# Vision tower layer on one core: the second batch's recurrence moves into the first batch's FFN

## Chip, cores and metric

One NeuronCore of one Trainium2 chip. The metric is the device time of one execution in microseconds (us); the number for a kernel is the median of several runs. Engines are called TensorE (PE in the profile, PEld its weight loads, PEq its sequencer), VectorE (DVE), ScalarE (ACT), GpSimd (POOL) and SyncE (SP, which issues plain DMAs here).

## What is computed

Four batches of 1024 tokens with 256 channels go through three parts, each with its residual. Cut to what matters (`_layernorm` has no gain or shift of its own):

```python
# x: (4, 1, 1024, 256)
h = tok(x)                        # tanh(x @ W1 + b1) @ W2, softmax over the axis of length 1, weights x
h = h + attn(layernorm(h))        # RWKV block
h = h + ffn(layernorm(h))         # routed attention

# attn:
xn = layer_norm(x); xx = token_shift(xn)
k, v = mix(xn, xx, att_mix_k) @ Wk.T, mix(xn, xx, att_mix_v) @ Wv.T
sr = sigmoid(mix(xn, xx, att_mix_r) @ Wr.T)
x = x + (sr * wkv(time_decay, time_first, k, v)) @ Wo.T      # wkv: a scan over the 1024 tokens
xn2 = layer_norm(x); xx2 = token_shift(xn2)
kf = square(relu(mix(xn2, xx2, ffn_mix_k) @ Wk_ffn.T))       # 1024 wide
x = x + sigmoid(mix(xn2, xx2, ffn_mix_r) @ Wr_ffn.T) * (kf @ Wv_ffn.T)

# ffn: the 512 tokens with the largest gate, 16 heads of 16
gate = sigmoid(t @ Wg); idx = top_k(gate, 512)
o = softmax(q k^T / 4) v @ Wo, of the kept tokens only
out = zeros; out[idx] = o * gate[idx]
```

## The kernel before

Each engine has its own instruction stream, written out by hand, and semaphores tie the streams together. Tokens lie on partitions in 8 tiles of 128, or channels on partitions in 2 halves of 128 with 1024 tokens along them. The order is that of laps (`LAPS`): `iteration(b, a, c, n)` does batch b's recurrence, output and FFN, the scores of batch a = b - 1, the attention of batch c = b - 2, and the preparation of batch n = b + 1. A role outside 0 to 3 is None and its instructions are left out. So lap 0 has no a and c, lap 1 has no c. A `tail` finishes batch 3's attention.

The steps of a lap, by their names in all streams:

- `wkv(b, d, steps)` (L1239): the recurrence, on DVE, for channel half d. Step 0 is a scan for the running exponent (L1252), 1 to 5 make the arguments of four exps, ScalarE does these (`wkv_exp`, L925), 7 multiplies by v, 8 and 9 are the two scans (L1283, L1286), 10 to 15 numerator and denominator, 16 the product with the inverse that ScalarE makes by Ln and Exp (`inverse_den`, L930). Step 4 waits for v, step 8 of d = 0 for r.
- `output` (TensorE L580) multiplies by Wo in four pieces, `norm2_add`, `norm2_stats`, `norm2_shift` (DVE) and `norm2` (TensorE transposes L502, ScalarE L888) make the second norm, `mix2`, `mix2_r` (DVE L1339, L1351) the shifted mixes.
- `hidden(b, f)` (TensorE L603, ScalarE L952 and L954): 16 blocks of the FFN's first product, eight for each half q of the tokens. `ffn_gate` (L593), `hidden_products(b, n)` (L615) the second product in four parts, `ffn(b, n)` (DVE L1360 to L1364) adds it up. `router`, `router_scales`, `router_logits`, `gates` (DVE) make the gate of each token.
- `gate_rows` lays the gates out along rows, `rank` (DVE L1406 to L1413) and `rank_counts` (TensorE L551) count for each token how many gates are larger, RANK (L1417) is the result. `scatter` (POOL L432) stores each kept row at its rank, SP's `kept` loads them back (L360).
- For batch a: `kept` (TensorE transposes L627), `own_values` (L646), `query_key` (L636), `qk_low` (DVE), `stack` (L660), `query_scores` (TensorE L671) 32 times with `maxima` (DVE L1428) behind each, `maxima_rows` and `max_low` after 16 and 32 of them.
- For batch n: `turn_x`, `tanh_layer`, `energies`, `pooling`, `pooled`, `norm_scales`, `norm_tokens`, `norm`, `mix`, and the projections k, v, r in four pieces each (`project`, L569; ScalarE L919 and L917).

PSUM is handed out by two rings: `banks` of three, `pairs` of two. `claim` makes TensorE wait until the entry as many places back was emptied by its reader (`bank_emptied`: `("kv", i)` by `ffn`'s first operation, `("hid", i)` by the Relu, `("x2", i)` by `norm2_add`).

The recurrence uses XN (mixed r, then the two scans), MB (E1, E2), EB (e1b, e2b), PP, V2, VR (v and r) and KB (k, then the result). The FFN of the same batch uses XN, MA, MB, EB, V2 and VR again. The attention's QS, KS, OT, AT and PR hold nothing before batch 0's rows are kept; only PR's first part receives the stacking constants.

## Time and profile before

| | us |
|---|---|
| median of 3 runs | 1027.21 (1026.74 to 1028.08) |
| the profiled run: its own time | 1026.18 |
| its span in the trace | 1024.2 |
| TensorE busy | 793.2 (77%) |
| DVE busy | 613.2 (60%) |
| ScalarE busy | 406.4 (40%) |
| GpSimd busy | 108.5 (11%) |
| granted TensorE clock, mean | 0.865 |

Times are counted from the start of the span. The rows of slices cut the span into 40 equal parts of 25.6 us, each digit a busy share in tenths. The granted clock is a share of TensorE's full speed: 1.0 is its level of 2.4 GHz, 0.50 that of 1.2 GHz, and what lies between is a stretch with both. An idle time stands in brackets behind the instruction that ended it, with the engine and line that released it.

### The profile page before, as it was taken

The numbers are of one execution on the slowest core, as the hardware profiler recorded it, in microseconds if no ns is written. First come the engines' busy times: TensorE is split into PE (matmuls) and PEld (weight loads), VectorE is DVE, ScalarE is ACT, GpSimd is POOL, SyncE is SP. The second block draws the span as 40 slices with busy tenths as digits, with TensorE's granted clock in tenths as the row PEclk, the third lists the DMA queues.
The fourth block names the chain that finished last, engine by engine and source line by source line (L and its number), as shares of the span: only waits on it lengthen the run. The fifth ranks groups of instructions, "written<-read, shape, count | busy, mean of one in ns | idle before, by whom it ended". The sixth has DMA issues, their size and how long they took to land.

```text
span 1024.2 us, 9449 instructions
## 1 busy us (share of the span) xinstructions
PE 793.2 (77%) x3428; PEld 428.8 (42%) x3428; DVE 613.2 (60%) x1082; ACT 406.4 (40%) x527; POOL 108.5 (11%) x103
## 2 busy tenths in 40 slices
PE   4550899950789888868889888778889967896884
PEld 2220476620536535313546545324546452352223
DVE  1688606789745678786714778796625853108511
ACT  1142234232263222585443222684441306640381
POOL 0100001041000010400020010400020003020002
PEclk9685899985799989977999989967999987995598
DMA  8000000011000000100010000000010000010001
GB/s 293 0 0 1 0 1 21 31 44 29 1 1 1 21 4 24 55 9 0 22 21 1 24 0 24 18 4 0 21 21 1 24 23 22 21 21 3 0 4 20
DMA packets 19804, 21.23 MB, mean 21 GB/s; under 512 B 4269, under 2 KB 17319, under 8 KB 19504
## 3 DMA queue, kind: packets, MB, share of 16 engines
q1 hardware_dynamic: 15920, 16.42, 5.0%
q0 software_dynamic: 3840, 4.22, 2.4%
q8 instruction: 28, 0.46, 0.2%
q14 instruction: 16, 0.13, 0.0%
HBM read 11.96 MB, written 10.78 MB: 22 GB/s over the span
## 4 chain that ended last, share of the span: by engine, by line
PE 51%; DVE 25%; ACT 11%; issue 9%; DMA 2%; POOL 1%; SPq 0%; DVEq 0%; POOLq 0%; ACTq 0%
PE PA L615 10%; PE PA L603 8%; PE PA L569 6%; DVE NM L1428 5%; PE PO L708 4%; PE PA L580 3%; PE PA L593 3%; PE PC L671 3%; PE PC L739 2%; PE PC L636 2%; PE PC L691 2%; ACT PR L999 2%; DVE STATS L1151 2%; PE PC L519 2%; PE PA L646 1%
## 5 line engine op out<-in xcount | busy, mean ns | idle before, releaser
L1428 DVE TENSOR_REDUCE NM<-PC 128x2 f32<-128x1024 f32 x128 | 151.1, 1217 | 146.4 <-PE PC L671 146.4
L603 PE MATMUL PA<-MA,WKF 128*128 128x512 f32 x256 | 134.0, 658 | 0.6 <-DVE MA L1351 0.6
L615 PE MATMUL PA<-WVF,VR 128*128 128x256 f32 x512 | 116.0, 382 | 0.0
L615 PEld LDWEIGHTS PA<-WVF,VR 128*128 128x128 f32 x512 | 95.8, 190 | 20.1 <-issue 8.0
L580 PE MATMUL PA<-WO,KB 128*128 128x256 f32 x128 | 38.3, 467 | 76.2 <-DVE KB L1311 76.2
L691 PE MATMUL PC<-QS,KS 64*128 64x512 f32 x256 | 68.8, 570 | 34.3 <-ACT PR L999 15.1
L671 PE MATMUL PC<-KS,QS 64*128 64x512 f32 x256 | 68.7, 560 | 32.4 <-DVE NM L1428 20.2
L418 POOL TENSOR_TENSOR RS<-VE,HALF 128x4 f32<-128x4 f32 x16 | 16.3, 1020 | 572.1 <-DVE VE L1371 347.6
L952 ACT ACTIVATE V<-PA 128x512 f32<-128x512 f32 x64 | 38.2, 597 | 92.3 <-PE PA L603 92.3
L999 ACT ACTIVATE PR<-PC 128x1024 f32<-128x1024 f32 x64 | 62.3, 1028 | 28.0 <-PE PC L691 27.8
L603 PEld LDWEIGHTS PA<-MA,WKF 128*128 128x128 f32 x256 | 48.7, 205 | 56.8 <-issue 53.4
L691 PEld LDWEIGHTS PC<-QS,KS 64*128 64x128 f32 x256 | 26.6, 218 | 109.6 <-ACT PR L999 51.3
L580 PEld LDWEIGHTS PA<-WO,KB 128*128 128x128 f32 x128 | 29.9, 240 | 87.9 <-issue 48.6
L671 PEld LDWEIGHTS PC<-KS,QS 64*128 64x128 f32 x256 | 25.7, 211 | 91.8 <-DVE NM L1428 49.6
L414 POOL TENSOR_TENSOR HOLD<-HALF 128x1 f32<-128x1 f32 x25 | 17.3, 694 | 267.9 <-ACT EE L1015 193.0
L888 ACT ACTIVATE XN<-PA,VEC 128x512 f32<-128x512 f32 x32 | 23.2, 776 | 54.1 <-PE PA L502 53.9
L708 PE MATMUL PO<-PR,VV 128*32 128x512 f32 x256 | 42.8, 745 | 1.6 <-DVE RANK L1417 0.8
L432 POOL DMA_INDIRECT kept_d<-KBT,RANK x32 | 42.1, 1314 | 9.0 <-issue 9.0
L708 PE MATMUL PO<-AT,VV 128*32 128x512 f32 x128 | 40.4, 714 | 1.2 <-ACT SEL L999 1.2
L954 ACT ACTIVATE VR<-V 128x512 f32<-128x512 f32 x64 | 40.3, 630 | 2.0
L708 PE MATMUL PO<-SEL,VV 128*32 128x512 f32 x128 | 40.3, 714 | 0.0
L1440 DVE RECIPROCAL RSUM<-PC 128x32 f32<-128x32 f32 x8 | 2.6, 340 | 57.8 <-PE PC L719 57.8
(167 smaller groups left out, 1317.4 us busy)
## 6 DMA issues: line engine op xcount, KB each, us to landing
HXS<-in_x SPq DMA_DIRECT2D x4, 1024.0 KB, 5.3
out_tokens<-XA SPq DMA_DIRECT2D x8, 512.0 KB, 3.0
SEL<-kept_d SPq DMA_DIRECT2D x4, 512.0 KB, 3.6
WKF<-in_w_kf SPq DMA_DIRECT2D x1, 1024.0 KB, 7.1
WVF<-in_w_vf SPq DMA_DIRECT2D x1, 1024.0 KB, 9.3
WK<-in_w_k SPq DMA_DIRECT2D x2, 256.0 KB, 6.8
WV<-in_w_v SPq DMA_DIRECT2D x2, 256.0 KB, 7.0
WO<-in_w_o SPq DMA_DIRECT2D x1, 512.0 KB, 10.0
```

The lines of the kernel that those rows point to most:

```text
L432: pool.indirect_dma_start(out=kept_d, out_offset=bass.IndirectOffsetOnAxis(ap=RANK[:, t:t + 1], axis=0), in_=KBT[:, t, :], in_offset=None, ...
L569: m = pe.matmul(dst, w[:, c, P * d:P * d + P], src[:, c, TQ * q:TQ * q + TQ], start=c == 0, stop=c == CH - 1)
L580: m = pe.matmul(dst[:, C * j:C * j + C], KB[:, d, P * t:P * t + P], WO[:, d, :], start=d == 0, stop=d == CH - 1)
L603: m = pe.matmul(dst, WKF[:, c, P * block:P * block + P], MA[:, c, TQ * q:TQ * q + TQ], start=c == 0, stop=c == CH - 1)
L615: m = pe.matmul(dst[:, C * j:C * j + C], HID[:, f, P * t:P * t + P], WVF[:, f, :], start=f == 0, stop=f == NF - 1)
L671: m = pe.matmul(dst[:, r, :], QS[64 * r:64 * r + 64, j, P * t:P * t + P], KS[64 * r:64 * r + 64, j, :], start=True, stop=True)
L691: m = pe.matmul(dst[:, i, :], KS[64 * i:64 * i + 64, j, P * t:P * t + P], QS[64 * i:64 * i + 64, j, :], start=True, stop=True)
L708: m = pe.matmul(PO[32 * i:32 * i + 32, :], VV[:, t, 4 * g + i, :], probs[:, i % 2, :], start=t == 0, stop=t == KT - 1, tile_position=(0, 3 ...
L952: act.activation(tmp, src, ACT.Relu).then_inc(s_relu[0], 1)
L954: act.activation(HID[:, f % NF, :], tmp, ACT.Square).then_inc(s_hid[0], 1)
L999: act.activation(SLOTS[(2 * step + n) % 4], src, ACT.Exp, scale=0.25).then_inc(s_p[0], 1)
L1428: dve.tensor_reduce(NM[:, t, 2 * j:2 * j + 2], src, AX.X, ALU.max, negate=True).then_inc(s_nm[0], 1)
```

## The change

Batches 0 and 1 are prepared together in the prologue. Lap 0 is replaced by `opening(0, 1)`, which does batch 0's recurrence and FFN and, between them, the norm, mixes, projections and recurrence of batch 1. Lap 1 is replaced by `second(1, 0, 2)`, which begins with `output(1)` and holds the ranking and scattering of batch 0, the FFN of batch 1, the scores of batch 0 and the preparation of batch 2. Laps 2 and 3 and the tail keep their order; the last part of a lap gets a name, `border`. Batch 1's recurrence has buffers of its own over the attention's tensors, chosen by functions of the batch. `mix` is split into `differ` and `mix_k`, `rank` into `rank` with a range and `rank_out`. Cut to its core, with short statements put on one line and the engine named ahead of its part (QF and KF lie over QS and KS):

```diff
+        with nc.sbuf_tensor("QF", [P, 2 * CH * T], F32) as QF:
+        with nc.sbuf_tensor("KF", [P, 2 * CH * T], F32) as KF:
...
+        XN1 = pairs_of(KF[:, 0:CH * (T + 1)])
+        PP1 = KF[:, CH * (T + 1):CH * (T + 1) + T + 1]
+        MB1 = pairs_of(OT[:, :, :].rearrange("p g n -> p (g n)"))
+        EB1 = pairs_of(PR[:, :, :, :].rearrange("p s i n -> p (s i n)"))
+        V21 = AT[:, :, :].rearrange("p c n -> p (c n)")
+        VAL1, REC1 = pairs_of(QF[:, 0:CH * T]), pairs_of(QF[:, CH * T:2 * CH * T])
...
 SP
             def iteration(b, a, c, n):
-                if n is not None:
+                if n is not None and n > 1:
                     load_x(n)
...
             for buf, src in FIRST[1:]:
                 sp.dma_start(buf[:], src).then_inc(s_w0[0], 16)
+            load_x(1)
             for buf, src in LOADS:
...
 POOL
+            def opening(b, n):
+                second_norm(b, 0); second_norm(b, 1); third_norm(b, 0); third_norm(b, 1)
+                second_norm(n, 0); second_norm(n, 1); scatter(b, 0); scatter(b, 1)
...
             first_norm(0)
-            for lap in LAPS:
+            first_norm(1)
+            opening(0, 1)
+            for lap in LAPS[1:]:
                 iteration(*lap)
...
 TensorE
+            def opening(b, n):
+                norm(b)
+                eng.wait_ge(s_w[0], ALL_LOADED)
+                project(b, "k"); project(b, "v"); project(b, "r")
+                norm(n)
+                output(b)
+                project(n, "k", range(2))
+                norm2(b, 0)
+                project(n, "k", range(2, 4))
+                norm2(b, 1)
+                hidden(b, 0); hidden(b, 1)
+                project(n, "v", range(2))
+                hidden(b, 2); hidden(b, 3)
+                project(n, "v", range(2, 4))
+                hidden(b, 4); hidden(b, 5)
+                project(n, "r", range(2))
+                hidden(b, 6); hidden(b, 7)
+                project(n, "r", range(2, 4))
+                for i in range(4): ffn_gate(b, i)
+                hidden_products(b, 0, None, ()); hidden_products(b, 1, None, ())
+                for f in range(8, 16): hidden(b, f)
+                hidden_products(b, 2, None, ()); hidden_products(b, 3, None, ())
+
+            def second(b, a, n):
+                output(b, range(3))
+                gate_rows(a)
+                output(b, range(3, 4))
+                rank_clear(a)
+                norm2(b, 0)
+                rank_counts(a, 0); rank_counts(a, 1)
+                norm2(b, 1)
+                for s in range(2, 5): rank_counts(a, s)
+                hidden(b, 0); hidden(b, 1)
+                for s in range(5, NT): rank_counts(a, s)
+                for f in range(2, 8): hidden(b, f)
+                for i in range(4): ffn_gate(b, i)
+                kept(a)
+                own_values(a, 0); own_values(a, 1)
+                hidden_products(b, 0, None, ())
+                query_key(a, 0); query_key(a, 1)
+                turn_x(n)
+                eng.wait_ge(s_stk[0], 1)
+                stack(a, 0); stack(a, 1)
+                hidden_products(b, 1, a, (0, 1))
+                tanh_layer(n)
+                stack(a, 2); stack(a, 3)
+                some_scores(a, 2, 6)
+                energies(n)
+                for f in range(8, 16):
+                    some_scores(a, 2 * f - 10, 2 * f - 8)
+                    hidden(b, f)
+                maxima_rows(a, 0)
+                hidden_products(b, 2, a, (22, 23))
+                some_scores(a, 24, 27)
+                norm(n)
+                hidden_products(b, 3, a, (27, 28))
+                some_scores(a, 29, 32)
+                project(n, "k")
+                maxima_rows(a, 1)
+                border(b, a, n)
...
 ScalarE
+            def opening(b, n):
...
+                hidden(b, 4); hidden(b, 5)
+                wkv_exp(n, 0, 0); wkv_exp(n, 0, 1)
+                for i in range(2):
+                    project(n, "r", range(i, i + 1)); wkv_exp(n, 0, 2 + i)
+                hidden(b, 6); hidden(b, 7)
+                project(n, "r", range(2, 4))
+                for i in range(4): ffn_gate(b, i)
+                act.preload_act_table_set("natural_log_exp_and_others")
+                inverse_den(n, 0)
+                wkv_exp(n, 1, 0); wkv_exp(n, 1, 1)
+                hidden(b, 8)
+                wkv_exp(n, 1, 2); wkv_exp(n, 1, 3)
+                for f in range(9, 13): hidden(b, f)
+                inverse_den(n, 1)
+                for f in range(13, 16): hidden(b, f)
+                act.preload_act_table_set("exp_and_others")
+                gate_exp(b)
...
 DVE
+            def opening(b, n):
+                wkv(b, 0, range(4)); norm_scales(n); norm_tokens(n); wkv(b, 0, (4, 5))
+                residual(b)
+                wkv(b, 0, range(7, 16)); wkv(b, 1, range(4)); wkv(b, 0, (16,)); wkv(b, 1, (4, 5))
+                differ(n)
+                wkv(b, 1, range(7, 17))
+                mix_k(n)
+                norm2_add(b, 0); norm2_add(b, 1); norm2_stats(b, 0)
+                norm2_add(b, 2); norm2_add(b, 3); norm2_shift(b, 0)
+                norm2_stats(b, 1); norm2_shift(b, 1)
+                mix2(b, 0); mix2(b, 1); mix_v(n); mix_r(n); mix2_r(b)
...
+                wkv(n, 0, range(6)); wkv(n, 0, range(7, 16))
+                wkv(n, 1, range(4)); wkv(n, 0, (16,)); wkv(n, 1, (4, 5))
+                ffn(b, 0)
+                wkv(n, 1, range(7, 10))
+                ffn(b, 1)
+                wkv(n, 1, range(10, 16))
+                router(b, 0)
+                wkv(n, 1, (16,))
+                router_scales(b, 0); router_logits(b, 0)
+                ffn(b, 2); ffn(b, 3)
+                router(b, 1); router_scales(b, 1); router_logits(b, 1); gates(b)
+
+            def second(b, a, n):
+                residual(b)
+                norm2_add(b, 0); norm2_add(b, 1); norm2_stats(b, 0)
+                norm2_add(b, 2); norm2_add(b, 3); norm2_shift(b, 0); norm2_stats(b, 1)
+                rank(a, range(2)); norm2_shift(b, 1); rank(a, range(2, 5))
+                mix2(b, 0)
+                rank(a, range(5, NT)); rank_out(a)
+                mix2(b, 1); mix2_r(b)
+                ffn(b, 0)
+                qk_low(a, 0); qk_low(a, 1)
+                all_maxima(a, 0, 2); ffn(b, 1); all_maxima(a, 2, 6)
+                pooling(n); router(b, 0); all_maxima(a, 6, 8)
+                pooled(n, range(4)); all_maxima(a, 8, 10)
+                router_scales(b, 0); all_maxima(a, 10, 12)
+                pooled(n, range(4, 8)); pooled_stats(n); all_maxima(a, 12, 16)
+                router_logits(b, 0); all_maxima(a, 16, 18)
+                norm_scales(n); norm_tokens(n); all_maxima(a, 18, 22)
+                max_low(a, 0); all_maxima(a, 22, 24); ffn(b, 2)
+                all_maxima(a, 24, 27); differ(n); mix_k(n)
+                all_maxima(a, 27, 29); ffn(b, 3); all_maxima(a, 29, 32)
+                border(b, a, n)
...
             pooled_stats(0)
+            pooling(1)
             norm_scales(0)
             norm_tokens(0)
-            mix(0)
+            pooled(1, range(4))
+            differ(0)
+            mix_k(0)
             mix_v(0)
             mix_r(0)
-            for lap in LAPS:
+            pooled(1, range(4, 8))
+            pooled_stats(1)
+            opening(0, 1)
+            second(1, 0, 2)
+            for lap in LAPS[2:]:
                 iteration(*lap)
```

## Rows read from the trace of the kernel before

**Rows 1.** Page, part 2: TensorE and its granted clock in 40 slices.
```profile
PE   4550899950789888868889888778889967896884
PEclk9685899985799989977999989967999987995598
```

**Rows 2.** Windows: stretch and length, PE, PEld, DVE, ACT, POOL busy, PEclk, DMA share, GB/s.
```profile
216.40:262.70 46.30, 4.73 (x10) 1.77 (x10) 44.71 (x42) 16.00 (x16) 16.34 (x10) 0.59 0.08 23
...
286.60:349.60 63.00, 58.64 (x243) 34.43 (x241) 30.80 (x32) 23.95 (x32) 0.00 (x0) 0.97 0.00 1
349.60:378.70 29.10, 22.86 (x53) 8.47 (x53) 26.75 (x82) 9.27 (x16) 3.91 (x2) 0.88 0.07 21
...
406.40:422.80 16.40, 15.60 (x114) 8.00 (x113) 13.76 (x40) 8.49 (x13) 0.00 (x0) 0.99 0.19 64
```

**Rows 3.** Timeline of DVE, prologue to output of batch 0: start, length, what [idle before].
```profile
33.19 2.68 DVE L1159 TENSOR_SCALAR KB<-HXS,SCR,SHN 128x256 f32<-128x256 f32 x8
38.33 2.36 DVE L1225 TENSOR_TENSOR MA<-XN 128x1024 f32<-128x1024 f32 x2 [2.46 <-ACT XN L888]
...
52.30 2.29 DVE L1252 TENSOR_TENSOR_SCAN PP<-DECN,KB 128x1024 f32<-128x1024 f32 x1 [4.43 <-ACT KB L919]
...
59.17 1.28 DVE L1270 SCALAR_TENSOR_TENSOR EB<-PP,DECN 128x1024 f32<-128x1024 f32 x1 [1.93 <-ACT VR L919]
...
87.19 1.23 DVE L1277 TENSOR_TENSOR V<-EB,VR 128x1024 f32<-128x1024 f32 x1 [1.19 <-ACT EB L925]
...
104.18 0.69 DVE L1318 TENSOR_TENSOR XA<-XA,PA 128x512 f32<-128x512 f32 x1 [3.09 <-PE PA L580]
```

**Rows 4.** Timeline of TensorE: output and FFN of batch 0, k projection, q product.
```profile
101.15 8.67 PE L580 MATMUL PA<-WO,KB 128*128 128x256 f32 x30 [16.27 <-DVE KB L1311]
...
118.68 15.70 PE L603 MATMUL PA<-MA,WKF 128*128 128x512 f32 x32 [0.62 <-DVE MA L1351]
...
142.86 7.07 PE L615 MATMUL PA<-WVF,VR 128*128 128x256 f32 x32
...
191.69 7.03 PE L569 MATMUL PA<-MB,WK 128*128 128x512 f32 x16
...
278.83 3.60 PE L636 MATMUL PC<-AT,WQ 128*128 128x512 f32 x8
```

**Rows 5.** Timeline of DVE: batch 1's recurrence, its scans.
```profile
216.49 2.28 DVE L1252 TENSOR_TENSOR_SCAN PP<-DECN,KB 128x1024 f32<-128x1024 f32 x1
...
227.61 2.28 DVE L1283 TENSOR_TENSOR_SCAN XN<-EB 128x1024 f32<-128x1024 f32 x1
...
239.03 2.29 DVE L1252 TENSOR_TENSOR_SCAN PP<-DECN,KB 128x1024 f32<-128x1024 f32 x1
```

**Rows 6.** Timeline of DVE: batch 0's `ffn(3)` and its gates.
```profile
191.89 0.69 DVE L1360 SCALAR_TENSOR_TENSOR PP<-PP,PA 128x512 f32<-128x512 f32 x1 [1.14 <-PE PA L615]
...
205.01 0.20 DVE L1392 RECIPROCAL GC<-ZP 128x8 f32<-128x8 f32 x1
```

**Rows 7.** Timelines of POOL and SP after RANK; last, the page's part 6: landing.
```profile
216.65 2.11 POOL L414 TENSOR_TENSOR HOLD<-HALF 128x1 f32<-128x1 f32 x1 [19.60 <-DVE RANK L1417]
...
228.85 1.84 POOL L432 DMA_INDIRECT kept_d<-KBT,RANK  x1 [0.30 <-issue]
...
433.95 0.98 POOL L432 DMA_INDIRECT kept_d<-KBT,RANK  x1 [0.30 <-issue]
...
236.51 0.37 SPq L360 DMA_DIRECT2D SEL<-kept_d  x1
...
SEL<-kept_d SPq DMA_DIRECT2D x4, 512.0 KB, 3.6
```

**Rows 8.** Timeline of DVE: three maxima in a row.
```profile
373.74 3.47 DVE L1428 TENSOR_REDUCE NM<-PC 128x2 f32<-128x1024 f32 x3
```

**Rows 9.** Timeline of TensorE, a hidden block after a wait; windows, the same place.
```profile
375.73 3.17 PE L603 MATMUL PA<-MA,WKF 128*128 128x512 f32 x4
...
375.00:378.00 3.00, 3.00 (x5) 1.46 (x6) 2.21 (x2) 0.00 (x0) 0.00 (x0) 0.50 0.00 0
```

More of the change, by code:

```diff
@@ L822, in iteration, with border @@
                     project(n, "k")
+                border(b, a, n)
+                if a is not None and n is None:
+                    attend(a, range(2, 16))
+                    finish(a)
+            def border(b, a, n):
+                if n is not None:
                     project(n, "v", range(3))
@@ L1125, in _ @@
             tanh_layer(0)
+            x_turned(1, range(1))
             energies(0)
[L1127 to L1136 removed]
+            x_turned(1, range(1, 2))
+            tanh_layer(1)
+            energies(1)
+            opening(0, 1)
+            second(1, 0, 2)
+            for lap in LAPS[2:]:
                 iteration(*lap)
@@ new lines, in second @@
+            def second(b, a, n):
+                residual(b)
+                norm2_add(b, 0)
+                norm2_add(b, 1)
+                norm2_stats(b, 0)
+                norm2_add(b, 2)
+                norm2_add(b, 3)
+                norm2_shift(b, 0)
+                norm2_stats(b, 1)
+                rank(a, range(2))
+                norm2_shift(b, 1)
+                rank(a, range(2, 5))
+                mix2(b, 0)
+                rank(a, range(5, NT))
+                rank_out(a)
+                mix2(b, 1)
+                mix2_r(b)
+                ffn(b, 0)
+                qk_low(a, 0)
+                qk_low(a, 1)
+                all_maxima(a, 0, 2)
+                ffn(b, 1)
+                all_maxima(a, 2, 6)
+                pooling(n)
+                router(b, 0)
+                all_maxima(a, 6, 8)
+                pooled(n, range(4))
+                all_maxima(a, 8, 10)
+                router_scales(b, 0)
+                all_maxima(a, 10, 12)
+                pooled(n, range(4, 8))
+                pooled_stats(n)
+                all_maxima(a, 12, 16)
+                router_logits(b, 0)
+                all_maxima(a, 16, 18)
+                norm_scales(n)
+                norm_tokens(n)
+                all_maxima(a, 18, 22)
+                max_low(a, 0)
+                all_maxima(a, 22, 24)
+                ffn(b, 2)
+                all_maxima(a, 24, 27)
+                differ(n)
+                mix_k(n)
+                all_maxima(a, 27, 29)
+                ffn(b, 3)
+                all_maxima(a, 29, 32)
+                border(b, a, n)
@@ L1459, in iteration, with border @@
+            def border(b, a, n):
+                router(b, 1)
+                if a is not None:
+                    max_low(a, 1)
+                router_scales(b, 1)
+                if n is not None:
+                    mix_v(n)
+                router_logits(b, 1)
+                if n is not None:
+                    mix_r(n)
+                gates(b)
+                rank(b)
+                rank_out(b)
             def iteration(b, a, c, n):
@@ L1515, in iteration @@
                 if n is not None:
-                    mix(n)
+                    differ(n)
+                    mix_k(n)
                 ffn(b, 3)
-                router(b, 1)
-                if a is not None:
-                    max_low(a, 1)
-                router_scales(b, 1)
-                if n is not None:
-                    mix_v(n)
-                router_logits(b, 1)
-                if n is not None:
-                    mix_r(n)
-                gates(b)
-                rank(b)
+                border(b, a, n)
                 if a is not None and n is None:
```

357 lines of the change are left out of this document (267 added, 90 removed).

## The prediction

> **What bounds the kernel now.** I read the page first: TensorE is busy for 793 of 1024 us, yet its row of slices dips in slices 1 to 4 and 9 to 10 [rows 1]. Then I cut the span into stages [rows 2]. The second lap begins with batch 1's recurrence, 46.3 us in which DVE is busy for 44.7 and TensorE for 4.7: batch 1 has no older attention to lay beside it. The rest of that lap is mixed: TensorE is 93% busy from 286.6 to 349.6, but from 349.6 to 378.7 DVE has 26.8 of 29.1 us and TensorE 22.9. Batch 0's FFN, in contrast, runs on TensorE without a gap [rows 4] while DVE has almost nothing to do. The change carries the DVE-only 46.3 us into that idle DVE time. Laps 2, 3 and the tail keep their order, so I work out only when the recurrence of batch 2 starts (422.8 us now [rows 2]) and move the rest rigidly. I work in the profiled run's time, 1026.2 us; the runs' median, 1027.2, is 1.0 more.
>
> **Prologue.** Batch 1's load moves ahead of the weights on SP's queue; the bytes in that queue are the same and all are in before the first projection. TensorE's transposes, tanh and energies of batch 1 fall into its wait for the pooling and normalising of batch 0. DVE gets the pooling while it waits for POOL, one half of `pooled` before `differ`, the other before the scan. A half is 2.8 us and the idle times there are 2.46 and 4.43 us [rows 3]; the last extra also holds 0.8 us of small operations, 3.6 in all. I take 0 (0 to 3 if batch 1's energies come late).
>
> **Recurrence of batch 0.** `norm_scales` and `norm_tokens` of batch 1 (0.4 + 2.7 us) go where DVE was idle for 1.93, of which the wait for the last r copy gives a part back: +0.8. `differ`, 2.36 us, goes where it was idle for 1.19: +1.2 [rows 3]. Batch 0's output then starts at 101.15 + 2.0 = 103.1. `mix_k` of batch 1 (2.5 us) lies in the 3.09 us before the first `norm2_add` [rows 3]. The four pieces of k projection (7.0 us in all, [rows 4]) go between output, transposes and FFN, where TensorE waits now; they push the transposes back, and `hidden(0,0)` starts near 120.9, against 118.68: in all +2.2.
>
> **Batch 0's FFN with batch 1's recurrence.** TensorE: a projection piece is a quarter of 7.03 us, 1.73 without the last drain, and a hidden block has the same four matmuls of 512 (eight took 15.70, the first of them cold); one `hidden_products`, and the four gates together, are 32 matmuls of 256, 6.9 [rows 4]. From 120.9, two hidden blocks, then 1.3 us waiting for `mix_v`, then 14 pieces (24.1), gates (6.9), two products (13.8) and two blocks (3.4): 173.8. DVE: `mix_v`, `mix_r`, `mix2_r` to 131.9, steps 0 to 5 with a wait for v to 139.2. Then ScalarE, strictly in its written order, gives the four exps only behind `hidden(b,5)` and r, by 145.8, and step 8 waits for the last r copy, 150.3. From step 8 to the next scan is 11.4 us and to the end of step 3 of the second half 4.9 more [rows 5]. With step 16, steps 4 and 5 and `ffn(0)`, DVE is at 172.4; the exps of the second half stand on ScalarE behind `hidden(b,8)` and are there at 175.4. Steps 7 to 9 take 5.6 us and `ffn(1)` follows, at 181.0. **Here is a new wait**: `hidden(b,10)` reuses the bank of product 1, which `ffn(1)` empties at 181.7, so TensorE stands for 7.9 us. After a pause it starts slowly: the four matmuls of a hidden block took 3.17 instead of 1.73 at a granted clock of 0.50 [rows 9], and the first eight of batch 0 lost 15.70 - 13.9 = 1.8; after 8 us I add 2.6. Six hidden blocks and two products (24.2) end at 208.5. `ffn(3)` to the gates is 13.3 us now, of which 4.9 are mixing that is no longer there [rows 6]: gates(0) are ready at 217.0, against 205.2. Batch 1's rwkv was ready long before, about 194.
>
> **The second lap.** Three output pieces run at once; gate rows and the fourth piece stand behind the gates. DVE does one thing after another: residual to 219.8, adds and statistics, shifts, ranks, mixing of the first half. The ranking of batch 0, eight tiles of about 1.05 us, stood ahead of the recurrence; now it is inside this chain, and TensorE is nearly idle from 213.8. `hidden(1,0)` starts near 236.6; now it starts at 286.6 [rows 2]. The lead is 50.0 us, its greatest. It is then used up:
> - *Kept rows.* RANK is out only at about 243.5. Now it takes 20.1 us from POOL's first operation after RANK (at 216.4) to SP's load, and 3.6 to landing [rows 7]. After lap 1 the same eight scatters came faster, by 3 to 4 us [rows 7]; DVE is nearly idle in the new place, so I take 16 + 3.6: rows in at 263.3, kept from 23.7 as the other bound. TensorE is through with hidden blocks and gates at 261: it waits 2.3 (up to 6).
> - *Order.* Transposes, own values, q and k (1.0, 3.4 and twice 3.4 us; q in [rows 4]) were done before `hidden(0)` and come after the gates now. From the rows' landing to `energies` (both products, stacks with their copies on ScalarE, turn, tanh) the chain is 48.0 us by the same durations.
> - *Maxima.* From there eight hidden blocks go with 16 score pairs: 20.8 us of TensorE. DVE has, beside the 16 maxima, pooling, router, pooled, scales, logits and norm. The present stretch 349.6 to 378.7 holds the same with 10 maxima and costs DVE 26.8 [rows 2]; six more at 3.47/3 = 1.16 [rows 8] make 33.7, less 0.6 for `max_low`, plus a little waiting: 34.0. DVE is the bound, and TensorE loses about 13 us.
> - *To the border.* Products 2 and 3, five more groups of maxima around `differ` and `mix_k`, the k projection: 33.7 us to its end. That is 263.3 + 48.0 + 34.0 + 33.7 = 379.0. The second `maxima_rows` now stands behind the k projection, so `max_low(1)` on DVE, and behind it `router_scales`, `mix_v`, logits and `mix_r`, wait some 4 us for it, and the v projection starts late. Gates(1) are ready 10.5 later, at 389.5.
>
> From gates to the next scan is 11.5 us (205.0 to 216.5, [rows 5, 6]), and three cold starts (after the kept rows, before the last scores, before v) cost 3.17 - 1.98 = 1.2 each, a block between two scores being 1.98: batch 2's scan starts near 389.5 + 11.5 + 3.6 = **404.6** instead of 422.8. **Sum: 50.0 - 31.8 = 18.2 us gained, 1008.0 profiled, median 1009.**
>
> **Two rules of the Trainium skill.** The scatters: an issue on POOL took 1.84 us beside the recurrence in lap 1 and 0.98 a lap later [rows 7]. The Trainium skill (SBUF — State Buffer, Who interferes with whom) says that a VectorE instruction with two SBUF inputs contends with a GpSimd instruction that reads SBUF, and one in a 2-port mode with any. By that rule the new place, beside `mix2` for some 5 us and then an idle VectorE, is the cheap one; both present places stand beside the recurrence, so the rows leave the cause open. The clock: by [rows 9] it stood at 0.50 after a short wait for DVE. The Trainium skill (TensorE: Matmul & The Clock Gate, HAM oscillation — how this bites in real kernels) says that bursts broken by waits can each begin at the low level; that is the slow rival below, which stands on rows of its own.
>
> **Rivals.**
> 1. *The lead stays whole.* If neither bank, kept rows nor maxima hold the second lap, it ends 50 us earlier: 977. For it: in the stretch from 286.6 to 349.6 TensorE is at 93% and DVE at 31 of 63 us, so work could be denser. Against: the same 32 maxima, 12 us of q, k and values, and the ranks must fit into a lap whose work starts later, and DVE is nearly full already where it mixes with the router. Half of it is thinkable: 993.
> 2. *Slower: a cold TensorE.* The new lap has more waits (213 to 237, the kept rows, the maxima, before v). At the low level, granted 0.50, a hidden block takes double. The TensorE-bound part of the new lap holds about 97 us of matmuls. If 19% of that is cold beyond what I counted, the 18 us are gone; that is the deciding point, a granted clock of about 0.84 over these stages where it is 0.97, 0.88 and 0.99 now [rows 2]. With a third cold it is +32 us: 1041. Against: the present lap waits too and keeps 0.88 or more.
> 3. *No change.* It does its move, but waits eat it within 2 us of the old time. That takes the upper bounds at once: prologue 3, kept rows 4, ScalarE's order another 5, cold starts 5. Then 1026.
> That the move does not happen at all I exclude: the new buffers are separate ones and nothing in the written order of the FFN waits for the attention.
>
> **How the numbers follow.** Forecast (998 to 1023): 0.76. Rival 1 at full, below 990: 0.08. Rival 2: 0.11. Rival 3: 0.05. The range 990 to 1024 takes in the bounds and leaves out rival 1 at full and rivals 2 and 3, and some of the forecast's own uncertainty. This kernel's measurement can tell about 0.2%, 2 us, from no change. Faster by more 0.84, same 0.05, slower 0.11.
>
> **What would show it.** Batch 1's scans beside batch 0's hidden blocks; TensorE idle for some 8 us before the third block of batch 0's second half, released by L1360 (`ffn(1)`); output(1) piece 4 near 221; SEL's load issued near 260; maxima without a gap, TensorE waiting for them, in some 34 us; v released by `mix_v` behind `max_low(1)`; batch 2's scan near 405. I am wrong if DVE isn't full in the maxima stage, if the scatters come much later, or if the clock there is below 0.84. Then the sum's step on lap 2 falls; if `hidden(1,0)` isn't within 5 us of 237, the step on the FFN does.

## The result, and the profile after

| | before | after |
|---|---|---|
| median of 4 runs, us | 1026.97 (1025.12 to 1028.08) | 1015.80 (1007.61 to 1017.88) |
| ratio, 95% interval | | 0.9882 [0.9857, 0.9907] |
| profiled run: own time; span | 1026.18; 1024.2 | 1016.20; 1014.4 |
| TensorE, DVE, ScalarE, GpSimd busy, us | 793.2, 613.2, 406.4, 108.5 | 812.6, 611.9, 405.5, 101.6 |
| granted clock, mean | 0.865 | 0.859 |

The change gains 11.2 us, 1.2% and clear of the spread; 18.2 were forecast. TensorE's 3428 matmuls are as many as before and have 19.4 us more of busy time: they took longer. The page of the kernel after, part 2, TensorE, DVE and the granted clock in 40 slices of 25.4 us:

```profile
PE   5660998868988878877999889877999958886894
...
DVE  1899858776127775896434777896435762119401
PEclk9785899887987798789989989779989987985598
```

TensorE's 5 and 0 in slices 9 and 10 [rows 1] have become 6 and 8, and DVE's sixth slice, 0 on the page of before, is 5. The hole is much shallower; it isn't gone.

Cut into the stages of the forecast, the windows of the kernel after (columns as in [rows 2]):

```profile
120.00:181.20 61.20, 52.50 (x170) 31.74 (x168) 47.25 (x46) 31.19 (x45) 0.00 (x0) 0.96 0.00 0
...
217.00:237.10 20.10, 11.44 (x79) 8.60 (x79) 19.26 (x63) 4.03 (x5) 2.01 (x2) 0.58 0.16 53
237.10:260.60 23.50, 23.50 (x92) 13.57 (x93) 8.89 (x19) 11.61 (x19) 9.51 (x10) 0.92 0.16 45
260.60:313.50 52.90, 47.23 (x189) 31.18 (x188) 13.56 (x14) 15.98 (x17) 0.00 (x0) 0.86 0.00 1
313.50:351.40 37.90, 29.75 (x66) 10.80 (x67) 33.07 (x86) 8.79 (x15) 3.95 (x2) 0.77 0.00 1
351.40:388.60 37.20, 31.77 (x122) 21.08 (x121) 22.85 (x31) 6.39 (x10) 1.01 (x1) 0.88 0.09 30
```

The first line is the overlap: DVE has 47.3 us of work there and TensorE 52.5, at a clock of 0.96. The 44.7 us in which DVE worked alone [rows 2] are gone. What took their place is the second line, 20.1 us of DVE's gates, ranks and mixing with TensorE half idle at 0.58; and from 260.6 on the second lap runs with TensorE below 90% and a granted clock of 0.86, 0.77 and 0.88.

The scans and the ends that carry the sum, timeline of DVE of the kernel after:

```profile
130.78 2.28 DVE L1493 TENSOR_TENSOR_SCAN KF<-DECN,KB 128x1024 f32<-128x1024 f32 x1
...
161.34 2.28 DVE L1493 TENSOR_TENSOR_SCAN KF<-DECN,KB 128x1024 f32<-128x1024 f32 x1
...
216.83 0.20 DVE L1633 RECIPROCAL GC<-ZP 128x8 f32<-128x8 f32 x1
...
243.33 0.17 DVE L1660 CAST RANK<-PO 128x8 uint32<-128x8 f32 x1 [2.69 <-PE PO L614]
...
389.88 0.68 DVE L1676 TENSOR_TENSOR OT<-PA,OT 8x512 fp32r<-8x512 f32 x1 [6.32 <-ACT OT L1150]
...
411.51 2.28 DVE L1493 TENSOR_TENSOR_SCAN PP<-DECN,KB 128x1024 f32<-128x1024 f32 x1
```

And the timeline of TensorE of the kernel after, the two places where the lead was to be fixed:

```profile
120.30 3.67 PE L666 MATMUL PA<-MA,WKF 128*128 128x512 f32 x8 [0.17 <-DVE MA L1592]
...
181.20 13.07 PE L666 MATMUL PA<-MA,WKF 128*128 128x512 f32 x24 [7.81 <-DVE EE L1601]
...
237.08 5.56 PE L666 MATMUL PA<-MA,WKF 128*128 128x512 f32 x8 [1.66 <-DVE MA L1592]
```

Step by step, in the profiled execution's time. Gates are ready at the end of the last operation on them (216.83 + 0.20 for gates(0)), and all stretches "from gates(0)" below are counted from there:

| step | forecast | measured |
|---|---|---|
| first scan of batch 0 | 52.3 | 51.7 |
| batch 0's output begins | 103.1 | 101.7 |
| `hidden(0,0)` | 120.9 | 120.3 |
| wait ahead of `hidden(0,10)` | 7.9 from 173.8 | 7.8 from 173.4 |
| last product of FFN(0) ends | 208.5 | 207.9 |
| gates(0) ready | 217.0 | 217.0 |
| `hidden(1,0)` | 236.6 | 237.1 |
| RANK out | 243.5 | 243.3 |
| kept rows in use | 263.3 | 260.6 |
| from there to the end of `energies` | 48.0 | 52.9 |
| the 16 maxima | 34.0 | 37.9 |
| to the end of the k projection | 33.7 | 37.2 |
| to gates(1) | 10.5 | 10.0 |
| gates(1) to batch 2's scan | 11.5, and 3.6 cold for the whole lap | 12.9 |
| batch 2's scan | 404.6 | 411.5 |

From that scan to the end it was 601.4 us before and is 602.9 now; in the profiles of the other versions it was between 598.9 and 602.0. The rest moves rigidly within some 2 us, as taken. The profiled run gained 9.8 of span: 18.2 less 6.9 at the scan, less 1.5 behind it.

The scatters came faster than taken. Timelines of POOL and of SP's queue, kernel after:

```profile
244.42 1.34 POOL L478 DMA_INDIRECT kept_d<-KBT,RANK  x1 [0.27 <-issue]
...
254.39 0.97 POOL L478 DMA_INDIRECT kept_d<-KBT,RANK  x1 [0.30 <-issue]
...
256.69 0.37 SPq L405 DMA_DIRECT2D SEL<-kept_d  x1
```

From RANK to SEL's issue it is 13.4 us; [rows 7] had 20.1, and I had taken 16.

What the second lap's TensorE waits for, by releaser (engine, line, releaser: us in total, times, longest); first the kernel before, 262 to 423 us, then the kernel after, 217 to 412 us:

```profile
PE PC L671 <- DVE NM L1428: 6.2, 5, 2.6
```

```profile
PE PC L734 <- DVE NM L1671: 14.1, 13, 2.7
PE PA L632 <- DVE EB L1406: 4.3, 1, 4.3
PE PC L597 <- DVE GC L1633: 3.9, 1, 3.9
```

The first line of after is DVE as the bound of the maxima: thirteen waits in place of five. Behind such waits the clock falls. Timeline of TensorE, kernel after, in the maxima:

```profile
328.65 1.98 PE L666 MATMUL PA<-MA,WKF 128*128 128x512 f32 x4
332.97 0.75 PE L734 MATMUL PC<-KS,QS 64*128 64x512 f32 x2 [2.34 <-DVE NM L1671]
334.10 0.80 PE L734 MATMUL PC<-KS,QS 64*128 64x512 f32 x2 [0.38 <-DVE NM L1671]
334.83 3.78 PE L666 MATMUL PA<-MA,WKF 128*128 128x512 f32 x4
```

The same hidden block takes 1.98 us and, two waits later, 3.78.

### The profile page after: what moved, and what is told of

Same layout as the page of the kernel before. It is cut to its first block, busy times and chain, and to the rows that moved or that the text cites. A ratio compares the mean times of both kernels' runs of the same rounds, so it can differ in the third digit from the quotient of the medians.

```text
span 1014.4 us, 9451 instructions
## 1 busy us (share of the span) xinstructions
PE 812.6 (80%) x3428; PEld 440.0 (43%) x3428; DVE 611.9 (60%) x1082; ACT 405.5 (40%) x527; POOL 101.6 (10%) x105
## 4 chain that ended last, share of the span: by engine, by line
PE 51%; DVE 26%; ACT 10%; issue 9%; DMA 2%; POOL 1%; SPq 0%; DVEq 0%; POOLq 0%; ACTq 0%
PE PA L678 9%; PE PA L666 8%; PE PA L632 7%; DVE NM L1671 6%; PE PO L771 4%; PE PA L656 3%; PE PA L643 3%; PE PC L699 3%; PE PC L734 3%; PE PC L802 2%; PE PC L754 2%; ACT PR L1158 2%; PE PC L581 2%; DVE STATS L1389 2%; PE PA L709 1%
## 5 line engine op out<-in xcount | busy, mean ns | idle before, releaser
L666 PE MATMUL PA<-MA,WKF 128*128 128x512 f32 x256 | 138.7, 680 | 9.6 <-DVE EE L1601 7.8
L678 PE MATMUL PA<-WVF,VR 128*128 128x256 f32 x512 | 119.4, 391 | 0.0
L678 PEld LDWEIGHTS PA<-WVF,VR 128*128 128x128 f32 x512 | 99.1, 196 | 19.9 <-issue 6.8
L734 PE MATMUL PC<-KS,QS 64*128 64x512 f32 x256 | 71.6, 585 | 37.0 <-DVE NM L1671 28.0
L643 PE MATMUL PA<-WO,KB 128*128 128x256 f32 x128 | 34.5, 433 | 35.2 <-DVE KB L1552 33.7
L643 PEld LDWEIGHTS PA<-WO,KB 128*128 128x128 f32 x128 | 27.6, 220 | 44.2 <-issue 20.0
L478 POOL DMA_INDIRECT kept_d<-KBT,RANK x32 | 36.8, 1149 | 9.1 <-issue 9.1
L1158 ACT ACTIVATE AT<-PC 128x1024 f32<-128x1024 f32 x32 | 32.9, 1029 | 7.4 <-PE PC L754 7.0
```

Of the source, the lines that this page charges most:

```text
L478: pool.indirect_dma_start(out=kept_d, out_offset=bass.IndirectOffsetOnAxis(ap=RANK[:, t:t + 1], axis=0), in_=KBT[:, t, :], in_offset=None, ...
L643: m = pe.matmul(dst[:, C * j:C * j + C], KB[:, d, P * t:P * t + P], WO[:, d, :], start=d == 0, stop=d == CH - 1)
L666: m = pe.matmul(dst, WKF[:, c, P * block:P * block + P], MA[:, c, TQ * q:TQ * q + TQ], start=c == 0, stop=c == CH - 1)
L678: m = pe.matmul(dst[:, C * j:C * j + C], HID[:, f, P * t:P * t + P], WVF[:, f, :], start=f == 0, stop=f == NF - 1)
L734: m = pe.matmul(dst[:, r, :], QS[64 * r:64 * r + 64, j, P * t:P * t + P], KS[64 * r:64 * r + 64, j, :], start=True, stop=True)
L1158: act.activation(SLOTS[(2 * step + n) % 4], src, ACT.Exp, scale=0.25).then_inc(s_p[0], 1)
```

## The experiments

Ratios are to the kernel before in the same session; its medians lay between 1025.5 and 1026.6. The matmuls of zeros and the doubled maxima go to spare places and change nothing of what is computed.

**The change again, unedited.** Is the result's spread real, and does the size hold?

> The changed kernel once more, beside the variants on the same chip. The first four runs spread from 1007.6 to 1017.9 us, the kernel before from 1025.1 to 1028.1. Theory A (the spread is TensorE's clock: the same instructions meet a cold or a warm TensorE in the second lap): the times spread again by several us, and a faster run has a higher mean granted clock. Theory B (one of the four runs was a stray): all within 3 us of 1016.

1013.72 us (1012.33 to 1017.32), ratio 0.9891 [0.9861, 0.9920]. The size holds: 11.7 us gained. Its scan comes 192.2 us after gates(0), against 194.5 in the first profile. The four runs lie within 5.0 us, where the first four lay within 10.3. The slowest had the lowest clock (0.858), but the order of the others is not that of their clocks, so neither theory is borne out in full.

**The bank.** `ffn(0,1)` is put directly behind `ffn(0,0)` on DVE, ahead of steps 7 to 9 of the recurrence:

```
 ffn(b, 0)
-wkv(n, 1, range(7, 10))
 ffn(b, 1)
-wkv(n, 1, range(10, 16))
+wkv(n, 1, range(7, 16))
```

> DVE does ffn(0,1) right behind ffn(0,0), ahead of steps 7 to 9 of batch 1's second half. Now TensorE stands 7.8 us before hidden(0,10), whose bank ffn(0,1) empties, while DVE itself waits 3.0 us for exps just before. Theory A (this wait is new and on the path: everything behind it hangs on it): the wait is gone, hidden blocks run through, gates(0) near 209 instead of 217, batch 2's scan near 403, time about 1008 (-8). Theory B (DVE's chain would have held the gates anyway: hidden blocks come earlier, but recurrence and router are late): the wait moves, gates(0) at 215 or later, time within 2 us of the changed kernel.

1005.57 us (1003.86 to 1006.82), 0.9807 [0.9785, 0.9829]: 8.1 us less than the change. The timeline of TensorE has the eight hidden blocks of the second half in one piece:

```profile
169.03 13.90 PE L666 MATMUL PA<-MA,WKF 128*128 128x512 f32 x32
185.92 15.48 PE L678 MATMUL PA<-WVF,VR 128*128 128x256 f32 x64 [2.99 <-ACT V L1111]
```

The eight blocks and the wait took 24.3 us in the change (169.79 to the products at 194.11) and take 13.9 here: TensorE is rid of 10.4 us, the wait and the slow start behind it, as worked out. But the gates gain only 5.9 (from `hidden(0,0)` to gates(0) 90.8 us instead of 96.7). The second line says why: the products now wait 3.0 us for ScalarE's Relus, the last three of which stand behind `inverse_den(1,1)` and so behind DVE's recurrence, and then take 15.5 us instead of 14.0. So theory B holds for some 4.5 us, theory A for the rest.

Batch 2's scan comes at 401.45 instead of 411.51. Of these 10.1 us 0.8 lie ahead of the edited place (`hidden(0,0)` starts at 119.5 instead of 120.3, a difference between two profiles of the same instructions), 5.9 are the edit's; 2.6 more come from a cold stretch that didn't occur here (last section), and 0.8 are spread behind it. That the edit caused the missing of the cold stretch isn't shown. The wait belongs to the order in which DVE's part was written, not to the overlap.

**The old order of the second lap**, with the overlap kept. TensorE's, ScalarE's and DVE's lists of lap 2 are put back to those before; its core on TensorE, cut:

```
+output(b, range(2))
+for s in range(NT):
+    rank_counts(a, s)
+output(b, range(2, 4))
+kept(a)
 norm2(b, 0)
-rank_counts(a, 0)
-rank_counts(a, 1)
...
 norm2(b, 1)
```

> The second lap goes back to the order of the kernel before: the ranking of batch 0 first (DVE, ahead of the residual), then kept rows, own values, q, k, stacks and scores spread over hidden(0) to hidden(7) and the gates, as laps 2 and 3 have them. Only the recurrence of batch 1 stays moved. Theory A (the second lap's own order costs: scores crowd where DVE is full and TensorE is cold): rows land near 248, hidden(1,0) later than 237, near 262, but the rest of the lap takes 136 us as before: batch 2's scan near 400 instead of 411.5, time about 1005. Theory B (the own order is right, since TensorE would stand idle for the kept rows for 20 us): scan near 420 or later, time 1020 to 1030.

1010.90 us (1006.97 to 1014.07), 0.9854 [0.9818, 0.9889]. The ranks are out at 230.86, 12 us after gates(0), where the new order needs 26.3. But I had left GpSimd's written order as it was, and the profile shows what that does. Timeline of POOL:

```profile
236.96 1.01 POOL L464 TENSOR_TENSOR RS<-VE,HALF 128x4 f32<-128x4 f32 x1 [21.74 <-DVE VE L1570]
241.60 1.01 POOL L464 TENSOR_TENSOR RS<-VE,HALF 128x4 f32<-128x4 f32 x1 [3.63 <-DVE VE L1570]
...
242.94 1.19 POOL L478 DMA_INDIRECT kept_d<-KBT,RANK  x1 [0.17 <-issue]
```

The first scatter stands behind both second norms and begins 12 us after RANK, where in the change it begins 1 us after; TensorE waited 21.2 us for the kept rows:

```profile
258.30 1.94 PE L690 MATMUL PC<-IDN,SEL 128*128 128x128 f32 x8 [21.16 <-DMA SEL<-kept_d]
```

Even so it is no slower than the change (the intervals overlap). Neither theory is borne out as written: this run does not measure the old order by itself, but the old order with the rows held back some 11 us by GpSimd's queue. The old order with the scatter first on GpSimd was not tried.

**No overlap.** Batch 1's recurrence goes behind all of FFN(0) on DVE and its exps and inverses behind all Relus on ScalarE, everything else as in the change; on DVE:

```
-wkv(n, 0, range(6))
-wkv(n, 0, range(7, 16))
...
 ffn(b, 3)
...
+wkv(n, 0, range(6))
+wkv(n, 0, range(7, 16))
+wkv(n, 1, range(4))
+wkv(n, 0, (16,))
+wkv(n, 1, (4, 5))
+wkv(n, 1, range(7, 17))
```

> One part undone: batch 1's recurrence stays in its own buffers but DVE and ScalarE do it after all of batch 0's FFN and gates, with nothing beside it; prologue, second lap and the rest as changed. Theory A (the gain comes from the overlap): gates(0) near 205 to 210, the recurrence ends 43 us later, about 250, batch 2's scan near 450, time about 1050 to 1058. Theory B (the overlap only moves the wait; the second lap would have taken it up anyway): less than 15 us slower than the changed kernel.

1048.51 us (1047.13 to 1049.88), 1.0226 [1.0198, 1.0254], from two runs; theory A, though 1.5 us below its range. Its window shows the hole back at full depth:

```profile
205.00:250.00 45.00, 1.19 (x2) 0.50 (x2) 41.93 (x38) 15.11 (x15) 0.00 (x0) 0.50 0.07 23
```

This splits the change into two parts. Against the unedited change of the same session the overlap is worth 1048.51 - 1013.72 = 34.8 us. The rest of the change alone costs 1048.51 - 1025.46 = 23.1 us. 34.8 - 23.1 = 11.7. The ranks come behind the recurrence here (RANK at 279.69) and not ahead of it (near 216 before), so scatters and load no longer lie beside it. That this lost cover is what the 23.1 us consist of is argued; they were not taken apart, and with the ranking left ahead of the recurrence the split would be another.

**The maxima's rows earlier.** On top of the bank edit, `maxima_rows(0, 1)` goes ahead of the k projection on TensorE and on ScalarE, run in two sessions:

```
 hidden_products(b, 3, a, (27, 28))
 some_scores(a, 29, 32)
-project(n, "k")
 maxima_rows(a, 1)
+project(n, "k")
```

> On top of ffn1_early (1005.6): in the second lap maxima_rows(0,1) goes ahead of the k projection on TensorE and ScalarE. Now max_low on DVE waits for it 6.3 us, and router_scales, mix_v, logits and mix_r stand behind. Theory A (this wait is on the path to gates(1)): v starts about 4 us earlier, gates(1) too, less 1.2 us that TensorE now waits for the last maximum: 1002 to 1004. Theory B (TensorE's k projection is the path and v waits only a little less): within 1 us of ffn1_early.

> ffn1_rows once more, with more rounds, as the base for best and best2 on the same chip: 1002 to 1004 again.

1003.27 us (1001.20 to 1003.89), 0.9772 [0.9748, 0.9796], and again 1001.19 us (1000.47 to 1002.57), 0.9760 [0.9747, 0.9774]. `max_low(1)` no longer waits, and from gates(0) to batch 2's scan it takes 187.3 us in both, against 191.1 with the bank edit alone. So the k projection between the last scores and DVE's next step cost 3.8 us.

**A warm TensorE.** On top of the bank edit, ten matmuls of zeros (bf16, 128 columns) ahead of each of scores 6 to 21, beside scores 24 to 26 and 29 to 31, and forty ahead of the v projection:

```
+def warm(k):
+    for _ in range(k):
+        pe.matmul(PO[:, P:2 * P], NONE[:, :], NONE[:, :], start=True, stop=True)
...
-some_scores(a, 2 * f - 10, 2 * f - 8)
+warm(10)
+some_scores(a, 2 * f - 10, 2 * f - 9)
+warm(10)
+some_scores(a, 2 * f - 9, 2 * f - 8)
...
+warm(4 * 10)
```

> On top of ffn1_early (1005.6): in the second lap TensorE does ten extra bf16 matmuls of zeros, 128 columns each, into unused columns of PO ahead of each score from 6 to 21, beside scores 24 to 31, and forty ahead of the v projection. They add about 0.6 us each time at full clock, where TensorE waits for DVE anyway. From scores 6 to 21 the granted clock is 0.73 and hidden blocks take 3.3 to 3.8 us where others take 1.98. Theory A (my sum missed by cold starts): the clock there goes to 0.95 or more, the stage from energies to hidden(1,15) shrinks from 39 us to 35, product 2, k and v run at full pace, time 1000 to 1002. Theory B (DVE is full there and sets the pace at either clock): clock up, time within 1.5 us of ffn1_early, or slower by what the extra matmuls add.

1002.89 us (996.67 to 1007.22), 0.9772 [0.9752, 0.9793]. Windows of the maxima, with the bank edit alone:

```profile
303.00:340.00 37.00, 30.52 (x73) 12.81 (x74) 31.94 (x86) 8.80 (x15) 3.94 (x2) 0.73 0.00 0
```

and with the zeros as well:

```profile
300.00:340.00 40.00, 39.98 (x250) 24.45 (x251) 34.18 (x87) 10.23 (x18) 3.95 (x2) 0.88 0.00 1
```

TensorE never stands, the clock is 0.88 instead of 0.73, seven of the eight hidden blocks take 1.98 us, and from gates(0) to the scan it is 186.8 us instead of 191.1. The added work fills waits and costs less than it brings; since it leaves TensorE no gap at all, whether it costs something isn't shown. This profile is of the fastest of five runs: 996.67, where the others took 1002.3 to 1007.2. By the medians, of two sessions, the gain over the bank edit is 2.7 us, and the two intervals overlap, so the time alone doesn't decide between the theories. The two runs further down that add zeros to other versions do.

**DVE as the bound.** On top of the bank edit, maxima 6 to 15 are taken twice, 11.5 us more of DVE and nothing else:

```
+if a == 0 and 6 <= i < 16:
+    dve.tensor_reduce(SPARE[:, i - 6, :], src, AX.X, ALU.max, negate=True)
```

> On top of ffn1_early (1005.6): DVE does each of maxima 6 to 15 of batch 0 twice, the extra one into a tensor of its own: ten more of 1.15 us, 11.5 us in all, in the stage where I took DVE for the bound. Theory A (DVE is the bound from energies(2) to hidden(1,15)): +10 to +12, 1016 to 1017. Theory B (TensorE at its low clock is the bound there, DVE has room): +5 or less.

1015.56 us (1013.31 to 1017.60), 0.9899 [0.9871, 0.9927]: 10.0 us of the 11.5 come out at the end by the medians, 9.4 by the ratios of the two sessions. From the end of `energies` to that of `hidden(1,15)` it takes 46.6 us instead of 37.3. The window of that stretch:

```profile
303.00:352.00 49.00, 34.55 (x76) 13.34 (x77) 44.29 (x96) 8.81 (x15) 3.95 (x2) 0.71 0.00 1
```

DVE is the bound of the maxima with some 2 us to spare. The clock, 0.71 against 0.73 in the same stage with the bank edit alone, has hardly moved, so it is DVE's time that comes out and not a colder TensorE. It isn't a bound without gaps: with the bank edit alone DVE is busy for 31.9 of 37.0 us there, and the zeros, which leave its work as it is, shorten the stage by 2.6. DVE and TensorE wait for each other in turn, and a slow hidden block lengthens DVE's wait.

**The bank edit with the old order**, this time with `norm2` and three hidden blocks ahead of the kept rows, to fill TensorE while they come; against the bank edit alone, on TensorE:

```
+for s in range(NT):
+    rank_counts(a, s)
+output(b, range(2, 4))
 norm2(b, 0)
-rank_counts(a, 0)
-rank_counts(a, 1)
 norm2(b, 1)
-for s in range(2, 5):
-    rank_counts(a, s)
...
+hidden(b, 2)
 kept(a)
```

> On top of ffn1_early (1005.6): the second lap in the old order as in old_order (ranking of batch 0 first, scores spread over hidden and gates), with norm2 and the first three hidden blocks ahead of the kept rows, so that TensorE has work while the rows are stored and loaded. old_order alone took 1010.9, 3 less than the changed kernel, with hidden(1,0) held to 273.7 by the rows. Theory A (early ranks and spread scores are better and only that wait cost): three hidden blocks fill 5 us of it: 997 to 1000. Theory B (the two edits overlap, as the kept rows' way through POOL is the path of that order and takes longer beside a busy DVE): 1002 to 1006.

1008.93 us (1008.64 to 1012.26), 0.9841 [0.9814, 0.9868]: some 3 us slower than the bank edit alone, which was timed in another session; the runs don't overlap, the intervals of the ratios do. GpSimd's order is the same here, the first scatter begins 12 us after RANK (237.87), and although TensorE now waits only 5.2 us for the rows, its clock over 229 to 300 us is 0.76. It fell outside both theories, and with the rows held back as before it leaves open what the old order would be worth.

**The same zeros in the unedited change**, to price the cold starts there: the edit of the warm run, on the kernel after.

> The changed kernel, with only the extra matmuls of zeros of warm_e in its second lap (around scores 6 to 31 and ahead of v). Theory A (about 4 to 5 us of the 6.9 that my sum missed up to batch 2's scan are cold starts in that stretch): from gates(0) to batch 2's scan 189 us or less instead of 194.5, energies(2) to hidden(1,15) 35 to 36 instead of 37.8, time 3 to 5 below the changed kernel, about 1010. Theory B (what I missed is DVE's and ScalarE's handshakes, at any clock): 192 or more, time within 1.5 us of the changed kernel.

1008.99 us (1007.20 to 1010.56), 0.9836 [0.9820, 0.9851], against 1013.72 unedited. The window that answers to the fifth stage above:

```profile
313.50:351.40 37.90, 37.73 (x242) 22.42 (x243) 33.08 (x86) 9.49 (x17) 3.95 (x2) 0.89 0.01 1
```

The clock is 0.89 where it was 0.77; from gates(0) to the scan it takes 188.1 us against 194.5 and 192.2 in the two profiles without the zeros. Timelines of TensorE, the change and then with the zeros, the end of `energies` and what follows `hidden(1,15)` and the k projection:

```profile
310.02 3.57 PE L589 MATMUL PC<-W,MB 128*128 128x1 f32 x16 [0.33 <-DVE NM L1671]
...
351.33 1.06 PE L742 MATMUL PA<-IDN,NM 128*8 128x128 f32 x4
...
388.51 0.60 PE L742 MATMUL PA<-IDN,NM 128*8 128x128 f32 x4
```

```profile
312.17 3.57 PE L589 MATMUL PC<-W,MB 128*128 128x1 f32 x16 [0.34 <-DVE NM L1683]
...
350.49 0.60 PE L742 MATMUL PA<-IDN,NM 128*8 128x128 f32 x4
...
384.48 0.60 PE L742 MATMUL PA<-IDN,NM 128*8 128x128 f32 x4
```

The maxima take 34.8 us instead of 37.7, and from there to the end of the k projection it is 34.0 instead of 37.2. The forecast had 34.0 and 33.7: with a warm TensorE both stages come out as worked out. Cold matmuls cost the change 4 to 6 us in the maxima and behind them.

**All together**: the bank edit, the rows earlier, and the zeros around scores 6 to 31 (not those ahead of v).

> ffn1_rows plus the extra matmuls around scores 6 to 31 (none ahead of v, whose wait is gone). Theory A (clock and DVE both bound that stage): 2 to 4 us below ffn1_rows, about 1000. Theory B (warm_e gained only through the run's luck): within 1.5 us of ffn1_rows.

998.04 us (997.26 to 999.22), 0.9730 [0.9716, 0.9743]. That is 27.6 us less than the kernel before and 3.1 less than the rows earlier without zeros in the same session, whose interval doesn't touch this one: theory A. From gates(0) to the scan it takes 183.9 us.

**And zeros during the ranking**, where the clock was 0.58:

```
 eng.wait_ge(s_room[0], 3)
+warm(50)
...
+warm(20, False)
...
+warm(8, False)
```

> best plus extra matmuls of zeros where TensorE waits between batch 0's gates and batch 1's first hidden block: 50 and 20 around the gate rows, 20, 20 and 8 each between the counts. There the clock is 0.58 and what stands in DVE's chain on TensorE (gate rows 1.94 us, output piece 3.57, two norm transposes 1.64 and 2.20, two hidden blocks 5.56) runs at half pace. Theory A (these are on the path to hidden(1,2)): the transposes at 1.04 each, the piece at 1.9, the blocks at 3.6: 4 to 5 us less from gates(0) to RANK, time about 996. Theory B (DVE's own chain hides them): less than 1.5 us, or slower by extra matmuls standing in front of ready work.

999.06 us (997.21 to 1004.00), 0.9755 [0.9734, 0.9775]: no gain. The windows and timeline of TensorE say why:

```profile
217.00:237.00 20.00, 16.48 (x183) 11.15 (x184) 19.04 (x55) 6.40 (x10) 3.50 (x5) 1.00 0.00 1
```

```profile
278.80 6.41 PE L679 MATMUL PA<-WVF,VR 128*128 128x256 f32 x16
```

The clock during the ranking is 1.00, and RANK is out 23.8 us after gates(0) instead of 27.6 in the version before it. But then half a product took 6.41 us that takes 3.72 in the version before it: 2.7 of the 3.8 us gained are lost again in this cold stretch. Neither theory had that.

## Why the prediction was right, and where it was not

The direction and the range held, and the mechanism in the main; one term of the second lap did not. The size was off: 18.2 us forecast, 11.2 measured. The errors partly cancel: the kept rows were priced 2.7 us too high, all else up to batch 2's scan 9.6 too low.

- **What bounds, the prologue and the recurrence of batch 0** held within 1.4 us at each step, of which some is luck: `hidden(0,0)`, at 120.3 here, starts between 119.0 and 122.7 in the profiles of the other versions, which are the same up to there. Batch 1's pooling and normalising lay in DVE's idle times, as taken.
- **FFN(0) with the recurrence** held within 1 us at each end, the wait for the bank included. That wait was a term of the sum, 7.9 us and 2.6 for the cold start; taking it away freed TensorE of 10.4 us, but gave only 5.9 at the gates, since ScalarE's Relus behind the recurrence hold the products next.
- **The ranking inside the chain** held: `hidden(1,0)` and RANK within 0.5 us, so the lead was 49.5 us and not 50.0.
- **Kept rows** were overpriced by 2.7 us: they were there before TensorE was through with its gates, which took the 2.3 us of waiting to nothing. (My own terms, 243.5 + 16 + 3.6, give 263.1 and not 263.3, and the 216.4 from which I counted [rows 7] is RANK itself, not POOL's first operation, 216.65.) The Trainium skill (SBUF — State Buffer, Who interferes with whom) made the place beside an idle VectorE the cheap one: the first two scatters took 1.34 and 1.49 us beside the mixing and the other six 0.97 to 1.01, against 1.84 beside the recurrence, so the trace agrees as far as it goes. [rows 7] has 0.98 us beside a recurrence as well, so what makes them slow isn't settled.
- **The step that failed is the term for cold starts**, three of 1.2 us for the whole second lap. I put them at three places where TensorE would stand long. The profile shows more of them, behind short waits in and after the maxima, and dearer ones: three of the eight hidden blocks there took 3.78 us, 1.8 more than the warm ones, not 1.2. The zeros recovered 6.4 us between the first profile and theirs (4.1 from the second, 4.3 with the bank edit), and the cold stretch at 288 to 294 us cost 2.6 more (below). That is some 9.0 where I had 3.6, and 5.4 of the 6.9 missed at the scan; counted from the second profile it is 6.7, and 3.1 more than I had. The Trainium skill (TensorE: Matmul & The Clock Gate, HAM oscillation — how this bites in real kernels) warns of bursts that begin at the low level after each wait. The trace agrees in part: behind two waits a hidden block of 1.98 us takes 3.78, but five of the eight blocks, some of them behind waits too, stayed at 1.98 to 2.06. I had used the warning only for the slow rival.
- **`energies`**: 48.0 us forecast. Where no cold stretch lies in it, as with the bank edit, it is 50.4 (255.09 to 305.48): 2.4 us more. I had left out waits of 0.2 to 0.5 us for ScalarE's copies, which add up to 2.7 us there; that they are those 2.4 is argued.
- **`max_low(1)`** waited 6.3 us, not 4, but the stage to gates(1) took 10.0 us and not 10.5, so that cost nothing beyond the forecast. What is left, 6.9 + 2.7 - 5.4 - 2.4 = 1.8 us, lies mostly between gates(1) and the scan: 12.9 us, and 12.7 with the zeros, where I had 11.5. The gate rows stand on TensorE behind three pieces of the late v projection, and DVE waits 3.9 us for them ahead of the ranks:

```profile
400.60 1.04 PE L597 MATMUL PC<-IDN,GC 128*128 128x128 f32 x8
...
402.73 0.29 DVE L1647 TENSOR_SCALAR ABOVE<-EE,GC 128x128 bf16<-128x128 f32 x1 [3.92 <-ACT EE L1121]
```

In the kernel before, the same wait was 2.3 us.

Of the rivals, **the whole lead kept** fell for the reason given against it: DVE is the bound of the maxima, and 9.4 to 10.0 of 11.5 us added there came out at the end. **Slower by a cold TensorE** names the right mechanism. Its deciding point was wrong: over the three stages from 260.6 to 388.6 the granted clock is 0.84 (0.86, 0.77 and 0.88, weighted by their 52.9, 37.9 and 37.2 us), just where that rival has all of the 18 us gone, and yet 11 were kept. The lowest clock lies in the stage where DVE is the bound and TensorE has slack, and so a cold TensorE cost 7 to 9 us and not 18 or more. By the forecast's own sign, a clock below 0.84 in the maxima, its step on lap 2 fell. **No change** fell with the ratio's interval.

What the forecast did not foresee at all is how much stood on the other side of the overlap: 34.8 us gained, 23.1 given back. My 50.0 less 31.8 cuts the same result at other places.

## What to carry to other kernels

Moving a phase that only DVE works in beside one that only TensorE works in can be worth most of its length, 34.8 of 46.3 us here, but count what the moved phase had covered: ranking, scatter and load had to find other places, and the rest of the change took two thirds back. When two chains share a rotating bank, look which reader stands behind a long chain on its engine; moving one line was worth 8.1 us here, against 11.7 for the whole change. And edit the order of every queue: two of these kernels began their scatters 12 us after RANK instead of 1 because a GpSimd list had not been moved with the rest. And count cold starts in a stage with many short waits, not only behind the long ones: here they were 7 to 9 us where 3.6 were forecast.

## What the hardware did that I had not expected

- **The clock falls though TensorE is busy for 79% of a stage** (29.75 of 37.9 us) and never waits over 2.4 us; with zeros in the waits the same stage is granted 0.89 instead of 0.77.
- **The same matmuls behind the same waits run cold in one kernel and not in another.** Timeline of TensorE in the second lap, the kernel after, and then with the bank edit, where the waits ahead are the same (1.57 us for `KHL`, 0.45 for `XN`):

```profile
288.29 5.58 PE L678 MATMUL PA<-WVF,VR 128*128 128x256 f32 x16
```

```profile
286.40 3.72 PE L678 MATMUL PA<-WVF,VR 128*128 128x256 f32 x16
```

The change, its repetition and the change with zeros in its maxima have this cold stretch. The version without the overlap doesn't have it. Of the versions with the bank edit and the new second lap only the last has it, and there it is longer. From the kept rows' use to the matmuls that follow both products it is 298.02 - 260.56 = 37.5 us in the change and 289.96 - 255.09 = 34.9 with the bank edit, which is the 2.6 us named above. What decides it is open.
- **How far runs of one kernel lie apart differs much, and why is open.** The runs of the change lie within 10.3 us in one session and 5.0 in the other, those of the kernel before within 2.7 to 3.8, those of the fastest version within 2.0. It doesn't follow the cold places: the bank edit with zeros, whose maxima are warm, has 10.6 us, and the bank edit with the rows earlier, whose maxima are as cold as the change's, 2.1 and 2.7.
